# Silu from its own activation table, softplus sums moved to GpSimd, and decays three pairs ahead in a state-space scan of four layers

## The diff under test

Both Silus become one ScalarE instruction each (`ACT.Silu`), which needs another activation table than Exp and Ln do; after each of the four Silus of an item the table of Exp and Ln is loaded again. The convolution's result and z are read by Silu straight from PSUM. In softplus, two 128x640 sums go from VectorE to GpSimd and ScalarE has one more pass (w - 1). The decays get six buffers in place of four and run three slots ahead in place of one. u of slot n and dt of slot n + 3 are spread together on TensorE. z is projected after B and C in place of before the x projection, the second half of the convolution is split over two slots, and reductions, gates and output projection change slots.

```diff
-ARENA = 19203 + 1280
+ARENA = 20803
...
+RATES, RATE_LEAD = 6, 3
...
 # TensorE
+            def convolve(i, taps):
+                for k in taps:
+                    mm = nc.tensor.matmul(ps_front, conv_w[:, k, i * P:(i + 1) * P], B["hn"][:, k:k + SEQ], start=(k == 0), stop=(k == CONV - 1))
...
+                if n == 2:
+                    pe.wait_ge(s["hn"], g + 1)
+                    pe.wait_ge(s["fold"], l + 1)
+                    convolve(0, range(CONV))
+                if n == 4:
+                    pe.wait_ge(s["xi"], g * 2 + 1)
+                    convolve(1, range(2))
+                if n == 5:
+                    convolve(1, range(2, CONV))
...
+            REDUCE = {6: 0, 7: 1, 8: 2, 11: 3, 13: 4, 15: 5}
+            REDUCE_BACK = {1: 6, 4: 7}
...
+            def burst_u(n, g, p):
+                if n == 0:
+                    pe.wait_ge(s["u"], g + 1)
+                pe.wait_ge(s["h"], g * STATES + n + 3)
+                spread_u(n, p)
+
+            def burst_dt(n, g, l, p, after):
+                m = n + RATE_LEAD
+                if m < STATES or after is not None:
+                    pe.wait_ge(s["da"], g * STATES + m + 1)
+                    if m == STATES:
+                        pe.wait_ge(s["rate"], after[1] + 1)
                         pe.wait_ge(s["dt"], g + 2)
...
+                        if n not in LATE:
+                            pe.wait_ge(s["da"], g * STATES + min(n + RATE_LEAD + 1, STATES if after is None else n + RATE_LEAD + 1))
+                        burst_u(n, g, p)
+                        if n not in LATE:
+                            burst_dt(n, g, l, p, after)
...
 # ScalarE
-                    nc.scalar.activation(B["cv"][:, 0, i, :], ps_front, ACT.Identity, bias=layer_vector(l, V_CONVB + i)).then_inc(s["cv"], 1)
-                if n == 4:
-                    act.wait_ge(s["cv"], g * 2 + 2)
-                    nc.scalar.activation(ex, whole(B["cv"]), ACT.Exp, scale=-1.0).then_inc(s["xe"], 1)
-                if n == 5:
-                    act.wait_ge(s["xc"], g + 1)
-                    nc.scalar.activation(ex, ex, ACT.Ln).then_inc(s["xl"], 1)
-                    act.wait_ge(s["xl"], g + 1)
-                    nc.scalar.activation(ex, ex, ACT.Exp, scale=-1.0).then_inc(s["xs"], 1)
+                    nc.scalar.activation(B["xi"][:, p, i, :], ps_front, ACT.Silu, bias=layer_vector(l, V_CONVB + i)).then_inc(s["xi"], 1)
+                    act.preload_act_table_set("natural_log_exp_and_others")
...
+                    nc.scalar.activation(whole(B["w"]), whole(B["w"]), ACT.Identity, bias=-1.0).then_inc(s["v"], 1)
...
+                if n in (13, 15):
+                    i = (n - 13) // 2
+                    if i == 0 and g >= 2:
+                        act.wait_ge(s["yg"], g * 2 - 1)
+                    act.wait_ge(s["z_full"], g * 2 + (i + 1))
+                    nc.scalar.activation(B["zs"][:, p, i, :], ps_front, ACT.Silu).then_inc(s["z"], 1)
+                    act.preload_act_table_set("natural_log_exp_and_others")
 
-            def decay(n, k):
+            def decay(k):
                 act.wait_ge(s["dtfull"], k + 1)
-                act.wait_ge(s["h"], k + 1)
-                nc.scalar.activation(B["da"][:, n % DEEP, :, 1:SEQ], ps_dt_pair[:, :, 1:SEQ], ACT.Exp).then_inc(s["da"], 1)
+                if k >= RATES:
+                    act.wait_ge(s["h"], k + (DEEP + 1 - RATES))
+                nc.scalar.activation(B["da"][:, k % RATES, :, 1:SEQ], ps_dt_pair[:, :, 1:SEQ], ACT.Exp).then_inc(s["da"], 1)
...
 # VectorE
-                if n == 11:
-                    dve.wait_ge(s["l"], g + 1)
-                    nc.vector.scalar_tensor_tensor(c, c, -1.0, a, ALU.add, ALU.subtract).then_inc(s["s1"], 1)
-                if n == 12:
+                if n == 13:
                     dve.wait_ge(s["q"], g + 1)
                     dve.wait_ge(s["s1"], g + 1)
-                    nc.vector.scalar_tensor_tensor(c, c, 0.0, cv, ALU.max, ALU.min).then_inc(s["s2"], 1)
-                if n == 13:
-                    dve.wait_ge(s["er"], g + 1)
-                    dve.wait_ge(s["s2"], g + 1)
-                    nc.vector.tensor_tensor(whole(B["dt"], p), whole(B["r"]), c, ALU.subtract).then_inc(s["dt"], 1)
+                    nc.vector.scalar_tensor_tensor(whole(B["w"]), whole(B["w"]), 0.0, whole(B["q"]), ALU.max, ALU.min).then_inc(s["s2"], 1)
...
 # GpSimd: the two clamps and the two products of the old Silus go, and
+                if n == 11:
+                    pool.wait_ge(s["l"], g + 1)
+                    pool.wait_ge(s["v"], g + 1)
+                    nc.gpsimd.tensor_tensor(whole(B["w"]), whole(B["w"]), whole(B["l"]), ALU.subtract).then_inc(s["s1"], 1)
                 if n == 13:
-                    pool.wait_ge(s["xi"], g + 1)
+                    pool.wait_ge(s["er"], g + 1)
+                    pool.wait_ge(s["s2"], g + 1)
+                    nc.gpsimd.tensor_tensor(whole(B["dt"], p), whole(B["r"]), whole(B["w"]), ALU.subtract).then_inc(s["dt"], 1)
```

More of the change, by code:

```diff
@@ L139, in program @@
         mb = phase("mamba", "pre_full pre_e pre_l pre_s pre_t pre_done raw w_z w_x w_o fold built rate diag nega0 nega "
[L140 to L141 removed]
+                            "sq ms lnv rs hn conv xi z_full z xd_full x96 bfull bev cfull cev "
+                            "wbc zdt_full abs relu e w l v q er s1 s2 dt u dtfull ufull da dbu h hc yfull yg o_full resid")
         fin = phase("fin", "sq ms lnv rs xn")
@@ L786, in two @@
                 B[name] = a.take(sets * 2 * SEQ).rearrange("p (s i t) -> p s i t", s=sets, i=2)
-            for n in ("ex", "ez", "cv", "c", "a", "r"):
+            for n in ("e", "w", "l", "q", "r"):
                 two(n)
@@ L791, in mamba_buffers @@
                 two(n, 2)
-            two("da", DEEP)
+            two("da", RATES)
             two("h", HDEEP)
@@ L858, in turn @@
                         new_layer(l + 1)
-                states(SPLIT, STATES, g, l, parity, None, one, two)
+                back = None if g == 0 else (g - 1, (g - 1) // BATCH, (g - 1) % BATCH)
+                states(SPLIT, STATES, g, l, parity, back, one, two)
                 after, layer_after = (None, None) if one is None else one[:2]
-                states(0, SPLIT, after, layer_after, 1 - parity, (g, l, b), after, two)
+                states(0, SPLIT, after, layer_after, 1 - parity, (g, l, b), two, two)
             def layer(l, last):
@@ L874, in mamba_loop @@
                 front(n, 1, 0, 1, 1)
-            states(0, SPLIT, 0, 0, 0, None, 0, (1, 0, 1, 1))
+            states(0, SPLIT, 0, 0, 0, None, (1, 0, 1, 1), (1, 0, 1, 1))
             for l in range(LAYERS):
                 layer(l, l == LAYERS - 1)
+            last = ALL - 1
+            states(SPLIT, SPLIT + 1, None, None, 1 - last % 2, (last, LAYERS - 1, BATCH - 1), None, None)
         def mamba_tensor(pe):
@@ L885, in mamba_tensor @@
             nc.tensor.matmul(ps[:, 7, :], pre2[:], B["pe"], start=True, stop=True).then_inc(s["pre_full"], 1)
+            def convolve(i, taps):
+                for k in taps:
+                    mm = nc.tensor.matmul(ps_front, conv_w[:, k, i * P:(i + 1) * P], B["hn"][:, k:k + SEQ], start=(k == 0), stop=(k == CONV - 1))
+                if k == CONV - 1:
+                    mm.then_inc(s["conv"], 1)
             def front(n, g, l, p, slot):
@@ L889, in front @@
                     pe.wait_ge(s["sq"], g + 1)
-                    pe.wait_ge(s["cev"], g + 1)
+                    if g > 0:
+                        pe.wait_ge(s["z"], g * 2)
                     pe.wait_ge(s["resid"], g + (BATCH - 2))
                     nc.tensor.matmul(ps_front, mean_w[:], B["sq"], start=True, stop=True).then_inc(s["ms"], 1)
[L893 to L911, removed]
+                if n == 2:
[7 more added lines that the diff above has]
+                    convolve(1, range(2, CONV))
+                if n == 7:
                     pe.wait_ge(s["w_x"], l * 16 + 16)
-                    pe.wait_ge(s["z"], g * 2 + 2)
-                    pe.wait_ge(s["xi"], g + 1)
+                    pe.wait_ge(s["xi"], g * 2 + 2)
                     for i in range(2):
@@ L917, in front @@
                     mm.then_inc(s["xd_full"], 1)
-                if n in (9, 10):
-                    i = n - 9
+                if n in (8, 9):
+                    i = n - 8
                     if i == 0:
@@ L924, in front @@
                     nc.tensor.matmul(ps_front, w_x[:, W_DT + i * P:W_DT + (i + 1) * P], B["x96"], start=True, stop=True).then_inc(s["zdt_full"], 1)
-                if n in (11, 12):
-                    k = n - 11
+                if n in (10, 11):
+                    k = n - 10
                     if k == 0:
@@ L934, in front @@
                     mm.then_inc(s["bfull"] if k == 0 else s["cfull"], 1)
+                if n in (12, 14):
+                    i = (n - 12) // 2
+                    if i == 0:
+                        pe.wait_ge(s["w_z"], l * 16 + 16)
```

(136 more changed lines are left out.)

4 lines of the change are left out of this document (1 added, 3 removed).

## What the kernel has to compute

```python
h = concatenate([silu(prepend_cond @ pre_w1) @ pre_w2, x], axis=1)
for l in range(4):
    n = rmsnorm(h, norm_w[l])
    xi, z = split(n @ in_proj_w[l].T)               # 256 channels each
    xi = silu(causal_conv4(xi) + conv_b[l])
    dt, B, C = split(xi @ x_proj_w[l].T)            # 8, 16, 16
    dt = softplus(dt @ dt_proj_w[l].T + dt_proj_b[l])
    # for each of 256 channels and 16 states, along time:
    #   s[t] = exp(dt[t] * A) * s[t-1] + dt[t] * B[t] * xi[t];  y[t] = sum over states of s[t] * C[t]
    y = (y + xi * D[l]) * silu(z)
    h = h + y @ out_proj_w[l].T
```

## The kernel as it stood

| | before |
|---|---|
| median of 3 runs | 2818.55 us (2817.63 to 2824.23) |
| profiled execution, its time / its span | 2823.96 us / 2822.2 us |
| PE / DVE / ACT / POOL busy, share of the span | 82% / 72% / 47% / 55% |
| DVE / PE / ACT / POOL busy in 1100 to 1500 us, inside the stack | 362.33 / 315.58 / 201.42 / 321.44 us |
| mean TensorE clock granted in 1100 to 1500 us | 0.91 |

### Profiler output for the unedited kernel

One profiled execution on the slowest core, in us unless ns is written; L12 is line 12 of the kernel. 1 busy time (PEld: TensorE's weight loads), 2 busy tenths in 40 slices (PEclk: granted clock), 3 DMA queues, 4 the chain that ended last, 5 costly groups with the idle time before them and its releaser, 6 DMA issues.

```text
span 2822.2 us, 38034 instructions
## 1 busy us (share of the span) xinstructions
PE 2314.9 (82%) x13484; PEld 1228.7 (44%) x13484; DVE 2021.1 (72%) x2267; ACT 1333.0 (47%) x2874; POOL 1539.5 (55%) x996
## 2 busy tenths in 40 slices
PE   8888888898677777877877777788787788888888
PEld 5665554555333333333333333333332366555456
DVE  4455447557299998999989999899999644545573
ACT  4445443433354554545454545455554354545334
POOL 3233323113387888878787878877887333334130
PEclk9999999999799998999899999989998799999999
DMA  3000010010000000000000000000000000000000
GB/s 109 0 0 0 0 69 0 0 70 0 10 1 1 1 3 4 12 1 1 1 6 12 1 1 1 6 3 1 1 1 1 0 1 0 0 0 1 1 0 15
DMA packets 9357, 23.54 MB, mean 8 GB/s; under 512 B 1360, under 2 KB 5808, under 8 KB 8208
## 3 DMA queue, kind: packets, MB, share of 16 engines
q1 hardware_dynamic: 9232, 21.87, 2.1%
HBM read 20.82 MB, written 1.05 MB: 8 GB/s over the span
## 4 chain that ended last, share of the span: by engine, by line
DVE 30%; issue 28%; PE 24%; POOL 12%; ACT 6%; POOLq 0%; DVEq 0%; DMA 0%; SPq 0%; ACTq 0%
DVE ps L1161 11%; DVE arena L1166 10%; POOL arena L530 7%; PE ps L610 3%; PE ps L949 3%; PE ps L584 3%; POOL arena L1209 3%; DVE arena L1136 2%; PE ps L901 2%; POOL arena L1234 2%; PE ps L593 2%; PE ps L572 1%; ACT arena L1092 1%; PE ps L601 1%; PE ps L735 1%
## 5 line engine op out<-in xcount | busy, mean ns | idle before, releaser
L1234 POOL TENSOR_TENSOR arena<-arena 128x640 f32<-128x640 f32 x512 | 800.1, 1572 | 262.6 <-DVE arena L1166 262.4
L1166 DVE TENSOR_TENSOR_SCAN arena<-arena,ps 128x640 f32<-128x640 f32 x512 | 761.2, 1487 | 17.7
L949 PE MATMUL ps<-arena,rep 32*128 32x320 f32 x2048 | 450.8, 515 | 285.1 <-DVE arena L1166 168.2
L1092 ACT ACTIVATE arena<-ps 128x638 f32<-128x638 f32 x512 | 357.4, 698 | 456.0 <-PE ps L941 454.3
L240 ACT ACTIVATE arena<-ps 128x512 f32<-128x512 f32 (+3 forms) x488 | 267.9, 561 | 529.6 <-PE ps L593 152.9
L530 POOL TENSOR_TENSOR arena<-arena 128x1024 f32<-128x1024 f32 x128 | 242.2, 1893 | 479.8 <-DVE arena L478 479.8
L1161 DVE TENSOR_TENSOR ps<-ps,arena 128x640 f32<-128x640 f32 x512 | 417.7, 816 | 85.9 <-PE ps L949 85.6
L941 PE MATMUL ps<-arena,rate 32*128 32x320 f32 x2048 | 451.5, 519 | 2.2 <-DVE arena L1136 2.2
L949 PEld LDWEIGHTS ps<-arena,rep 32*128 32x128 f32 x2048 | 172.3, 197 | 554.3 <-DVE arena L1166 329.8
L243 DVE COPY arena<-ps 128x512 f32<-128x512 f32 (+1 forms) x344 | 242.5, 710 | 213.6 <-PE ps L291 85.0
L416 ACT ACTIVATE arena<-ps,arena 128x256 f32<-128x256 f32 x512 | 235.1, 477 | 73.8 <-DVE arena L472 73.8
(11 more groups left out here) (144 smaller groups left out, 3465.0 us busy)
## 6 DMA issues: line engine op xcount, KB each, us to landing
bq<-in_bq SPq DMA_DIRECT2D x5, 1024.0 KB, 5.8
bo<-in_bo SPq DMA_DIRECT2D x3, 1024.0 KB, 7.8
m<-in_mtaps SPq DMA_DIRECT2D x4, 512.0 KB, 4.5
resid<-in_x SPq DMA_DIRECT2D x4, 256.0 KB, 4.1
wk<-in_wk SPq DMA_DIRECT2D x2, 512.0 KB, 4.6
wv<-in_wv SPq DMA_DIRECT2D x2, 512.0 KB, 7.5
wo<-in_wo SPq DMA_DIRECT2D x2, 512.0 KB, 8.5
wf<-in_wf SPq DMA_DIRECT2D x2, 512.0 KB, 9.0
```

Of the source, the lines that this page charges most:

```text
L949: mm = nc.tensor.matmul(ps_u(n, k), rep[rows, q * 8:q * 8 + 8, :].rearrange("p e n -> p (e n)"), B["u"][rows, p, i, :], start=True, stop=True)
L1092: nc.scalar.activation(B["da"][:, n % DEEP, :, 1:SEQ], ps_dt_pair[:, :, 1:SEQ], ACT.Exp).then_inc(s["da"], 1)
L1166: nc.vector.tensor_tensor_scan(whole(B["h"], n % HDEEP), whole(B["da"], n % DEEP), ps_dbu(n), 0.0, ALU.mult, ALU.add).then_inc(s["h"], 1)
L1234: nc.gpsimd.tensor_tensor(B["h"][:, n % HDEEP], B["h"][:, n % HDEEP], B["csb"][:, p:p + 1, :].to_broadcast([P, 2, SEQ]), ALU.mult).then_in ...
```

## Expected

VectorE was taken to set the pace: 2818.6 us less 137.9 us (sums 112.6, wait 25.3) gives 2680.7 us, plus 20 us net growth from table loads, about 2700 us; range 2620 to 2775 us.

## On the chip

Slower: a run takes 0.93% more time than it did.

| | before | after |
|---|---|---|
| median (6 runs each) | 2816.9 us (2813.67 to 2824.23) | 2843.86 us (2837.68 to 2851.91) |
| ratio after / before | | 1.0093 (95% interval 1.0073 to 1.0112) |
| profiled execution, time / span | 2823.96 / 2822.2 us | 2844.55 / 2842.8 us |
| PE / DVE / ACT / POOL busy | 82% / 72% / 47% / 55% | 84% / 68% / 55% / 48% |
| mean TensorE clock granted, whole span | 0.937 | 0.921 |

The account below looks back on a forecast made before the run.

Parts of the forecast that it names:

- VectorE sets the pace and loses 138 us: In the stack, VectorE is the busiest engine, 362 of 400 us; the change takes 138 us off it, leaving 2680.7 us.
- the two moved sums and the wait ahead of them: On VectorE over 32 items: sums of 112.6 us go, and 25.3 us of the 53.2 us wait before the first.
- Table loads: 20 us net: On ScalarE, 256 loads of 1283 ns, 328 us, mostly fit its idle time; net growth put at 20 us.
- overrun of 192 us: A slot with a Silu holds ScalarE 3.8 us against VectorE's 2.3: 1.5 us over, 128 times; part reaches VectorE.
- The decays' lead should hide: Decays made ahead on ScalarE, with TensorE's lead of a slot, should hide most of the 192 us overrun.
- The way to slower: TensorE cannot get ahead because convolution fills its slots; all 192 us exposed, 2873 us; slower given chance 0.10.

## Review

### Why the prediction was wrong

Forecast were 2700 us, a gain of 4%; measured were 2843.86 us, 0.9% slower. The reason in one line: what the change gained on VectorE was eaten by two costs that reach VectorE through the spread of u on TensorE, the table loads (79 to 87 us) and the lead of three slots for the decays (65 to 73 us).

- **"VectorE sets the pace and loses 138 us": about right, but only without these two costs.** The prediction took the two moved sums and the wait ahead of them off VectorE and came to 2681 us before any new waits. With ReLU in place of Silu (which is not the function asked for, and stands here only to do without the loads), no table loads, and the decays one slot ahead in place of three, the kernel took 2692.7 us, 124 us under before. That this is so near 2681 us is in part luck: the product's old waits for u, 85.9 us, went with the new order of the operations, and 95.1 us of others came. This gain is one of the whole, not of the moved sums: in the kernel before, moving the sums alone brought 18.6 us. There GpSimd still had the old Silus, VectorE's remaining clamp of softplus went from 801 to 2032 ns, started while GpSimd was at its own product (+39.4 us), and the product waited 43.5 us more for u.
- **"Table loads: 20 us net": right mechanism, too small; the first step that failed.** The loads themselves were foretold, 256 of 1283 ns; how much of them reaches VectorE was put at 20 us. A load on ScalarE holds the next decay, TensorE waits for that decay before it spreads more, and VectorE waits for u. Taking the loads away and nothing else (ReLU takes 527 ns, Silu 528) brought 86.6 us with the lead of three and 78.5 us with the lead of one: 0.31 to 0.34 us for each of 256 loads. The claim that TensorE's own lead and the decays' lead would hide most of an overrun of 192 us was a guess, and less than two thirds of it was hidden. The Trainium skill, page "ScalarE: Activation LUTs", section "What ACT_TABLE_LOAD costs", gives 1283 ns and about 1380 ns of drain for every switch. The trace has the 1283 ns and not the drain: the Silu that ends at 1511.69 us is followed by the load at 1511.70, and the decay behind it starts at 1513.00.
- **"The decays' lead should hide": the second step that failed.** The prediction took the lead as a shelter and gave it no price. With the lead set back from three to one and all else as in the change, the kernel took 2771.2 us, 72.7 us less; without loads the same step was worth 64.5 us. The scan's idle time is 17.7 us before, after, and with the lead of one, none of it put down to a decay: there was nothing to shelter; what VectorE waited for was u. And the lead has a due date at its other end: in slot 13 TensorE's program now spreads the next item's first dt, ahead of the skip product (xi * D), the reduction and u of slot 14. GpSimd has this dt ready 0.03 us after the gate (y * silu(z)) for which the skip product waits in any case (median of 30 items), so the spread cannot be done in that wait and comes on top of it: the skip product starts 1.55 us behind the gate with the lead of three, 0.15 us with one. These 1.40 us, 32 times, are the 44.8 us by which VectorE's wait ahead of slot 14 differs, 97.0 to 52.2 us. Another 20.5 us of the 72.7 are in slots 6 and 7 and go with the clock (next point), and 4.5 us are at the start, where three decays in place of one are made one after the other before the first scan (750.66 to 755.13 us).
- **The granted clock makes the waits longer.** TensorE's granted clock has two levels, 1.2 and 2.4 GHz. Behind 2.27 us of standing still it was first 1.00, then from 1543.30 us on the lower level: 0.52 in 1545.00 to 1550.30 us, where the skip product took 1.44 us. This product took 1.43 us in the mean of the 32 items; in the kernel before it took 1.06 us in the mean, and 0.70 to 0.78 us in the items with a clock of 1.00. Between the products of slots 5 and 7, VectorE's two waits for u were 0.3 us an item together where the clock was 1.00 and 1.8 us where it was 0.74; in the change 9 of 30 items had 1.00 there, with the lead of one 24. Why the clock falls in one item and not in the next was not followed up. Over the whole span it was 0.921 in the change, 0.940 with the lead of one, 0.956 without loads and with the lead of one.
- **The way to slower was named, with the wrong extent.** It said that the 192 us of overrun would be exposed whole, 2873 us. The time came near it, but by less than half of that overrun and the unpriced lead; that it came near is luck.

Taken together, from before: -124 us for what the rest of the change does, +79 for the loads, +73 for the lead, in all about +27 us (each step starts from the kernel of the step before it, so that the sum has to close; taken in the other order the loads are 87 and the lead 65). A third cost lies within the 124 us, and the prediction had no term for it: the convolution now stands a slot earlier in TensorE's order, waits there for VectorE's norm (30.5 us, all 32 items), and VectorE waits 32.1 us ahead of the product of slot 1, where it waited 0 before. This wait is 31.3 to 32.6 us in every kernel with the new order, whatever the loads and the lead; that the convolution's place is its cause is read from the timeline and was not tried. What stays open besides: how the rest of the new order (z late, convolution split) counts within the 124 us.

### What to carry to other kernels

A deeper lookahead has two ends: the consumer gets slack, and the producer's input falls due that much earlier; find the place where the lookahead crosses into the next item, and see when that input is ready and what stands behind it there. In an engine that runs in order, a piece of work that is early for one consumer stands in front of all the others (here 1.4 us of spread in front of u), so see first whether that consumer waits at all. The same kernel with and without the piece tells more than the length of the wait ahead of it: TensorE stood 100.1 us for dt in one kernel and 91.4 us for the gate at the same place in the other. And the cost of a short stall on an engine with idle time (here 1.28 us of load) is read from the slot in which it falls, not from the engine's total.

### What was not expected of the hardware

- A table load costs 1283 ns with no drain seen on either side, and in this kernel 0.31 to 0.34 us of it reached the end.
- VectorE and GpSimd hold each other up when both work on operands in SBUF. VectorE's clamp took 800 ns in the 31 items in which it started 0.16 us ahead of GpSimd's product, and that product took 2.04 us instead of 1.54 (kernels before and after). With the sums alone moved, GpSimd's product started 0.16 us ahead in 31 items, kept its 1.55 us, and the clamp took 2.07 us. Whichever starts second pays. The Trainium skill, page "GPSIMD Engine Reference", section "1. Specifications", has GpSimd share its SBUF interfaces with VectorE, with contention from VectorE instructions with two SBUF inputs; the trace agrees (2.04 for 1.54 us). The products and scans, which read PSUM as well, kept 824 and 1486 ns.
